# Two-layer attention on 32x32 images: the last normalised chunk of the next batch moved from slot 63 to slot 62

## The edit

Chunk 7 of the next batch's z0 leaves slot 63 and joins chunk 6 in slot 62. The table is read by `z0_at` for the periods of batches 0 to 6 (the first period has a table of its own), so 7 periods change. ScalarE's normalisation of chunk 7 moves from slot 63 to slot 62, and the high part on VectorE and the low part on GpSimd from slot 64 to slot 63. No wait, buffer or other slot changes: chunk 7 still waits for the low part of chunk 5 before it writes `z_staging`.

```diff
-Z0_AT = {53: (0,), 54: (1,), 55: (2,), 56: (3,), 60: (4,), 61: (5,), 62: (6,), 63: (7,)}
+Z0_AT = {53: (0,), 54: (1,), 55: (2,), 56: (3,), 60: (4,), 61: (5,), 62: (6, 7)}
```

## What the kernel has to compute

```
x: (8, 512, 32, 32) float32; T = 1024 positions; B = 8 batches
# layer 0
xn = group_norm(x, 32 groups, eps 1e-5)
q, k, v = qkv_w @ xn + qkv_b            # 8 heads of 64 channels
a = softmax(q^T k / sqrt(64)) v         # per head, 1024 x 1024
x = x + proj_w @ a + proj_b
# layer 1
hn = group_norm(x, 32 groups, eps 1e-6)
q, k, v = (q_w, k_w, v_w) @ hn + biases # one head of 512 channels
x = x + proj_w @ (v softmax(q^T k / sqrt(512))^T) + proj_b
```

## Baseline

| what | value |
|---|---|
| time, median of 3 runs | 2770.5 us (2767.24 to 2772.18) |
| profiled execution: time; span in the trace | 2774.0 us; 2772.2 us |
| granted TensorE clock, mean | 0.976 |
| TensorE busy | 2586.8 us (93%) |
| VectorE, ScalarE, GpSimd busy | 67%, 66%, 45% |
| chain that ended last | PE 72%, DVE 14%, DMA 6%, ACT 3%, issue 3%, POOL 2% |
| L1353, GpSimd low part of a unit | x256, 2142 ns each |
| L664 on TensorE, a 12-matmul piece of 128x512 | 391 ns a matmul |
| `probs_t<-probs_hl` transposes, issue to landing | x576, 4.5 us median |
| `wide<-w_wide` loads, issue to landing | x23, 1024 KB, 5.9 us |
| `y<-x_z` stores, issue to landing | x32, 512 KB, 4.4 us |

### One profiled run, no edit

One profiled execution on the slowest core, in us unless ns is written; L12 is line 12 of the kernel. 1 busy time (PEld: TensorE's weight loads), 2 busy tenths in 40 slices (PEclk: granted clock), 3 DMA queues, 4 the chain that ended last, 5 costly groups with the idle time before them and its releaser, 6 DMA issues.

```text
span 2772.2 us, 60044 instructions
## 1 busy us (share of the span) xinstructions
PE 2586.8 (93%) x24704; PEld 1597.0 (58%) x24704; DVE 1845.6 (67%) x3456; ACT 1838.0 (66%) x2585; POOL 1234.5 (45%) x891
## 2 busy tenths in 40 slices
PE   8788899999999999999999999999999999999798
PEld 5455454665556655566545655566655655466446
DVE  4587567766767667675777667676676756776524
ACT  3756677666876678666776668766786667766441
POOL 3503664256622665236641566326552356414330
PEclk9978899999999999999999999999999999999899
DMA  6988797879778987789877897788977889678603
GB/s 200 177 143 176 156 191 142 155 148 190 151 144 159 173 185 137 138 163 180 178 134 155 156 189 147 138 163 178 182 142 139 167 169 178 136 127 155 159 16 77
DMA packets 1324529, 429.28 MB, mean 155 GB/s; under 512 B 1249120, under 2 KB 1297632, under 8 KB 1320800
## 3 DMA queue, kind: packets, MB, share of 16 engines
q1 hardware_dynamic: 1321616, 420.20, 77.5%
q10 hardware_dynamic: 2640, 5.24, 0.5%
HBM read 99.51 MB, written 23.07 MB: 44 GB/s over the span
## 4 chain that ended last, share of the span: by engine, by line
PE 72%; DVE 14%; DMA 6%; ACT 3%; issue 3%; POOL 2%; SPq 0%; ACTq 0%; DVEq 0%
PE work L664 42%; PE work L747 10%; PE scores L699 9%; PE scores L664 8%; DMA probs_t<-probs_hl 6%; DVE small L1033 5%; DVE probs_hl L1055 3%; DVE work L1095 1%; ACT probs L894 1%; PE work L853 1%; ACT probs_hl L908 1%; PE work L721 1%; POOL probs_hl L1353 1%; DVE small L1038 1%; PE scores L863 1%
## 5 line engine op out<-in xcount | busy, mean ns | idle before, releaser
L894 ACT ACTIVATE probs<-scores,small 128x1024 f32<-128x1024 f32 x576 | 689.7, 1197 | 578.3 <-DVE small L1038 577.2
L1033 DVE TENSOR_REDUCE small<-scores 128x1 f32<-128x1024 f32 x576 | 700.4, 1216 | 474.9 <-PE scores L699 276.7
L1353 POOL TENSOR_TENSOR probs_hl<-probs,probs_hl 128x1024 f16<-128x1024 f32 x256 | 546.3, 2142 | 59.8 <-ACT probs_hl L908 58.8
L1358 POOL TENSOR_TENSOR nat<-staging,nat 128x512 f16<-128x512 f32 x192 | 262.4, 1367 | 691.5 <-ACT nat L930 690.5
L1055 DVE SCALAR_TENSOR_TENSOR probs_hl<-probs,small,probs_hl 128x1024 f16<-128x1024 f32 x320 | 447.2, 1398 | 14.4 <-ACT probs_hl L908 14.4
L747 PE MATMUL work<-probs_t,nat 128*64 128x256 f16 x6144 | 373.6, 280 | 47.2 <-DMA probs_t<-probs_hl 46.3
L699 PE MATMUL scores<-nat 64*128 64x512 f16 x3072 | 386.0, 385 | 33.3 <-ACT probs L894 32.3
L664 PE MATMUL work<-z,wqkv_pair 128*128 128x512 f16 x1536 | 365.1, 391 | 49.1 <-DVE pv_staging L1087 22.1
L747 PEld LDWEIGHTS work<-probs_t,nat 128*64 128x64 f16 x6144 | 342.9, 113 | 77.0 <-issue 43.4
L908 ACT ACTIVATE probs_hl<-probs,small 128x1024 f16<-128x1024 f32 x320 | 363.9, 1137 | 13.7 <-DVE small L1051 13.7
L664 PE MATMUL work<-probs_t,att_u 128*128 128x128 f16 x6144 | 353.9, 219 | 12.7 <-ACT staging L927 7.4
(11 more groups left out here) (112 smaller groups left out, 2600.4 us busy)
## 6 DMA issues: line engine op xcount, KB each, us to landing
wide<-w_wide SPq DMA_DIRECT2D x23, 1024.0 KB, 5.9
wide<-x SPq DMA_DIRECT2D x21, 1024.0 KB, 5.7
y<-x_z SPq DMA_DIRECT2D x32, 512.0 KB, 4.4
wqkv_pair<-w_pairs SPq DMA_DIRECT2D x31, 512.0 KB, 5.1
probs_t<-probs_hl SPq DMA_TRANSPOSE x576, 4.5
z_staging<-x SPq DMA_DIRECT2D x32, 256.0 KB, 3.9
att_u<-x SPq DMA_DIRECT2D x16, 512.0 KB, 4.9
wqkv_pair<-w_pairs SPq DMA_DIRECT2D x31, 256.0 KB, 4.0
```

The source lines that it names most:

```text
L894: nc.scalar.activation(probs32[k % P32_SLOTS], scores[:, k % BANKS0, :, :].rearrange("p a t -> p (a t)"), ACT.Exp, bias=exp_bias[:, k % BA ...
L1033: v.tensor_reduce(neg_max[:, k % BANKS0:k % BANKS0 + 1], scores[:, k % BANKS0, :, :], AX.XY, ALU.max, negate=True).then_inc(neg_max_done, 1)
L1353: g.tensor_tensor(probs_lo[k % BOTH_SLOTS], probs32[k % P32_SLOTS], probs_hi[k % BOTH_SLOTS], ALU.subtract).then_inc(lo_by_gpsimd, 1)
L1358: g.tensor_tensor(split_home(piece, 1), stg[:, STAGE_NO[piece] % 2, :], split_home(piece, 0), ALU.subtract).then_inc(split_done, 1)
```

## A guess before measuring

TensorE was taken to bound the kernel where the change acts: 14.4 us from closed qkv gaps plus 5 us at pv0, minus 2 us for later waits, gave 17 us, or 2753 us, range 2743 to 2764.

## Measured

The edit hardly moved the run time (+0.43%).

The changed kernel takes 2778.6 us (median of 7; 2775.7 to 2786.3), the kernel before 2768.5 us (median of 7; 2766.0 to 2772.2). The ratio is 1.0043, 95% interval 1.0032 to 1.0053: 10.0 us slower, where 17 us faster was forecast (from the 2770.5 us known then).

The account below looks back on a forecast made before the run.

Parts of the forecast that it names:

- The gap at the qkv piece closes: TensorE, qkv piece of slot 65: the 2.06 us wait for chunk 7's low part closes in 7 periods, 14.4 us.
- chunk 7's high and low parts: VectorE makes the high part near 1922.6, GpSimd the low part by about 1924.6, before TensorE's piece at 1925.0.
- The longest wait of that kind, 9.1 us: TensorE's seven qkv waits: the longest taken for the unchanged first period, leaving 2.07 us for each of the rest.
- ScalarE's delay of the next unit's high part: ScalarE normalises chunk 7 by about 1919.7 in a 3.86 us idle stretch, so unit 62's delayed high part costs nothing.
- The transpose of slot 62's unit: Its issue comes 1.2 us later, since its low part on GpSimd gives way to chunk 7.
- The load of 1 MB into `wide` can go out near 1921: Load issued at 1923.90 before can go out near 1921, so the transposes behind it meet less traffic.
- The pv0 piece comes 2 us sooner and still starts without a longer wait: TensorE's pv0 piece, which waited 1.49 us for a transpose: 0.7 us gained a period, 5 us in all.
- The way named for a slower outcome (2779 us): Late transpose lands behind wide load and store; TensorE loses 1.2 us in 7 periods; slower by over 0.2%: chance 0.04.
- the 2 us that the forecast set aside for later waits: Later waits for transposes may take back some 2 us in all.

## Afterwards

### Why the prediction was wrong

Forecast: 2753 us, 17 us below the 2770.5 us known then. Measured: 2778.6 against 2768.5 us, 10.0 us slower. The main cause: the change closed a gap of 2.06 us on TensorE, ahead of the 12 matmuls (the qkv piece) that need chunk 7. But the next wait of TensorE, for a transpose of probabilities behind 1.5 MB of other transfers, grew from 1.49 to 3.87 us; and behind that one long gap TensorE's granted clock fell from 1.00 to 0.66 of full speed, so that the 48 matmuls that follow (the pv0 piece) took 4.15 us in place of 2.81. Over the seven changed periods those pieces took 32.2 us in place of 21.2, while the waits and the qkv pieces together stayed the same to within 0.2 us: 11 us lost, against 10.0 measured. A kernel with the change and one wait more, which cuts the idle time into 1.8 and in most periods some 2 us again, took 2770.2 us, and its seven pv0 pieces 21.3 us.

- The gap at the qkv piece closes: right. It started without a wait, 2.2 us sooner in its period (in the first changed period 6.88 us of 9.14 are left); chunk 7's high and low parts came when forecast (two casts in 0.75 us; GpSimd done at 1923.91 + 2.38 = 1926.29, or 1924.64 once the 1.65 us are taken off by which this period runs behind, against 1924.6 forecast).
- The longest wait of that kind, 9.1 us, was taken for one of a period that is not changed: wrong. It lies in the first of the seven changed periods. The sum was not touched by it, as it counted 2.06 us in seven periods.
- That ScalarE's delay of the next unit's high part costs nothing: right. It waited 1.83 us for `z_staging` and was still idle for 1.21 us ahead of the next exponential.
- The transpose of slot 62's unit (128 x 1024 probabilities), the last of the four that the pv0 piece needs, goes out 1.2 us later: right, 1.24 us.
- The load of 1 MB into `wide` can go out near 1921, 2.9 us sooner: wrong, and it carries the next step. Normalising chunk 7 sooner freed the load only on paper, since SyncE issues in order and had the transpose of slot 61's unit ahead, which it issued from 1922.65 to 1924.63. The load gained 0.87 us of issue and none of landing: it took 7.0 us in place of 5.9.
- The pv0 piece comes 2 us sooner and still starts without a longer wait, so that the 2.06 us are kept and 0.7 us more gained a period: this is the step that failed. The piece started 0.17 us later, behind a wait of 3.87 us. The wait of 1.49 us before was the sign that its start is set by the landing of the transpose, not by TensorE. Making TensorE's earlier piece sooner can only lengthen such a wait. With the load of 1 MB put behind the transpose, the transpose landed 4.2 us after its issue in place of 6.6, and the kernel took 2748.9 us.
- Left out of the sum altogether: the clock. The trace of the kernel before showed it already, in one of its seven periods, where a gap of 2.95 us was followed by a pv0 piece of 4.33 us in place of 2.81.
- The way named for a slower outcome (2779 us) hit the time for another reason. It charged 1.2 us a period to the late transpose. With only chunk 7's low part put back, so that the transpose goes out 1.1 us sooner, pv0 starts only 0.1 to 0.4 us sooner; that kernel took 2769.1 us because its gaps are 1.77 and 1.84 us again and its pv0 piece takes 2.81 us, in six of seven periods.

What stays open: why filling the gap with matmuls brought back only 3.6 of the 10 us. The pv0 piece took 2.81 us in five of seven periods, but the transpose landed later in some (8.2 us from its issue in one, against 6.6). Open, too, is what decides the clock behind a gap of 2 to 3.3 us: a gap of 2.07 us was followed by a slow piece, one of 3.24 us by a fast one. And no run measured the 2 us that the forecast set aside for later waits.

### What to carry to other kernels

When two waits of one engine follow each other, the later one with a release that does not depend on the earlier, closing the earlier gains little or nothing: follow the release of the later one first, here through the queue of transfers. Even with the load out of the way, closing the gap of 2.06 us opened one of 1.54 us at the later wait. For a bulk load that shares a queue with a small transfer on the critical path, the order of issue decides: the load one slot later, behind the transpose, brought 21.7 us without the change (2747.7 against 2769.4 us). And on TensorE look at how idle time is spread, not only at its sum.

### What the hardware showed that I had not expected

- A wait can make a kernel faster. TensorE held back for 1.8 us a period took the time from 2778.6 to 2770.2 us, as the granted clock over the pv0 piece was 1.00 in six of seven periods and no longer 0.66. Gaps of 3.9 to 4.3 us were followed by the lower clock in seven cases of seven; gaps of about 2 us only now and then: at pv0 in one of the seven periods of the kernel held back, and at the qkv piece in one of the kernel before (4.45 us in place of 2.76). Between them the length does not tell: 3.24 and 3.28 us were followed by 2.81 us for the 48 matmuls, 2.53 and 3.32 us by 4.38 and 4.43.
- A transpose behind 1.5 MB of load and store holds the issuing queue: 4.5 to 5.6 us for its issue, against 1.8 us when only the store was ahead of it, and its landing depends little on its own issue: issued 1.24 us later, it landed 0.2 us later in the period shown.
- VectorE's cast of chunk 7 took 1.87 us beside GpSimd's subtraction of a unit, while in the changed kernel two such casts took 0.75 us together.
